# A transformer block on eight cores: the first token block's feed-forward layers as plain products, with the query, key and value weights written back from the ring

**Profile.** How to read it: one execution, slowest core, us unless ns; L and a number is a source line. 1 busy time by engine, 2 the same in 40 slices (tenths; PEclk the granted TensorE clock), 3 DMA queues, 4 the chain that set the end, 5 groups by cost and what they waited for, 6 DMA issues and landing times.

```text
span 5939.4 us, 95551 instructions; the slowest of 8 cores (5893.7 to 5939.4 us)
## 1 busy us (share of the span) xinstructions
PE 5017.1 (84%) x33922; PEld 3121.0 (53%) x33922; DVE 2281.6 (38%) x5615; ACT 1344.3 (23%) x3353; POOL 732.6 (12%) x1302
## 2 busy tenths in 40 slices
PE   5667897766766668888999989899899999999994
PEld 3333343455555423344688843344588864468852
DVE  3443223355555553222244423322244430455433
ACT  2211111232211100111564400011775530100000
POOL 1111222111010111222100001223000013000000
PEclk8888999878887889999999999999999999999997
DMA  7767999856666788999777798866333345767554
GB/s 151 146 138 147 165 169 213 191 162 176 174 173 161 177 213 189 200 179 197 158 164 170 166 176 209 245 191 217 95 97 96 97 118 152 235 216 229 152 151 158
DMA packets 406127, 1011.22 MB, mean 170 GB/s; under 512 B 45411, under 2 KB 74212, under 8 KB 383076
## 3 DMA queue, kind: packets, MB, share of 16 engines
q0 software_dynamic: 161632, 488.72, 41.1%
q1 hardware_dynamic: 244036, 516.39, 29.1%
HBM read 1093.01 MB, written 224.40 MB: 222 GB/s over the span
## 4 chain that ended last, share of the span: by engine, by line
PE 60%; DMA 23%; DVE 8%; issue 3%; ACT 3%; DVEq 2%; SPq 0%; POOL 0%; ACTq 0%; POOLq 0%
PE pb L846 20%; PE pb L802 12%; PE pb L882 10%; PE pb L772 10%; DMA w<-xf 8%; DMA w<-big 6%; PE pb L686 3%; PE pb L721 3%; DMA ring<-wo 3%; ACT tmp L1337 2%; DMA ring<-wq 2%; DMA ring<-w 2%; DMA ring<-wob 2%; DVE xf L948 1%; DMA big<-x 1%
## 5 line engine op out<-in xcount | busy, mean ns | idle before, releaser
L846 PE MATMUL pb<-big,ring 128*128 128x256 bf16 x14336 | 1832.5, 280 | 33.5 <-DVE big L1108 9.4
L846 PEld LDWEIGHTS pb<-big,ring 128*128 128x128 fp8e4 x14336 | 1435.4, 101 | 322.2 <-issue 48.9
L1337 ACT ACTIVATE tmp<-pb,eb_sb 128x64 bf16<-128x64 f32 (+4 forms) x2720 | 1003.1, 504 | 1481.0 <-DVE pb L1063 906.3
L772 PE MATMUL pb<-big,ring 128*128 128x512 bf16 x4224 | 984.4, 391 | 53.5 <-DMA ring<-wq 46.1
L802 PE MATMUL pb<-ring,big 128*128 128x512 bf16 x4096 | 935.6, 391 | 88.5 <-DMA ring<-wo 64.3
L686 PE MATMUL pb<-Vb,tmp 128*128 128x129 bf16 x4352 | 483.3, 225 | 466.4 <-ACT tmp L1337 275.9
L882 PE MATMUL pb<-ring,big 128*128 128x512 fp8e4 x3584 | 800.5, 387 | 86.5 <-DMA ring<-w 33.4
L802 PEld LDWEIGHTS pb<-ring,big 128*128 128x128 bf16 x4096 | 405.4, 100 | 612.5 <-issue 167.2
L772 PEld LDWEIGHTS pb<-big,ring 128*128 128x128 bf16 x4224 | 418.3, 100 | 565.9 <-issue 128.2
L686 PEld LDWEIGHTS pb<-Vb,tmp 128*128 128x128 bf16 x4352 | 348.0, 100 | 568.8 <-issue 520.3
L882 PEld LDWEIGHTS pb<-ring,big 128*128 128x128 bf16 x3584 | 354.6, 99 | 529.8 <-issue 126.2
(11 more groups left out here) (104 smaller groups left out, 2866.5 us busy)
## 6 DMA issues: line engine op xcount, KB each, us to landing
ring<-w SPq DMA_DIRECT2D x1344, 256.0 KB, 3.5
ring<-wq POOLq DMA_DIRECT2D x408, 256.0 KB, 12.4
ring<-wo POOLq DMA_DIRECT2D x256, 256.0 KB, 9.1
ring<-wob POOLq DMA_DIRECT2D x256, 256.0 KB, 5.3
w<-xf POOLq DMA_DIRECT2D x64, 896.0 KB, 6.6
xf<-x SPq DMA_DIRECT2D x50, 1024.0 KB, 11.0
wqb<-wq POOLq DMA_DIRECT2D x34, 1024.0 KB, 10.7
ring<-wqb POOLq DMA_DIRECT2D x136, 256.0 KB, 4.5
```

Source lines behind the costliest of these rows:

```text
L772: m = t.matmul(out, piece(n)[:, (c % 8) * 128:(c % 8 + 1) * 128], xn_moving(c), start=(c == 0), stop=(c == 31))
L846: m = t.matmul(half2(bk), piece8(n)[:, c * 128:(c + 1) * 128], op_moving(src, SLOT_OF[k], c), start=(c == 0 and k in (0, 1, 2, 6)), stop=( ...
L1337: m = s.activation(PT[:, g % 4, off:off + w], pb[S0 + g % 2][:, off:off + w], AF.Exp, bias=eb[:, col:col + 1], scale=SCALE)
```

**Starting point.**

| quantity | value |
|---|---|
| median of the runs | 6120.29 us (5947.66 and 6292.91) |
| profiled execution, its own time | 5940.93 us |
| its span in the trace, slowest core | 5939.4 us (cores 5893.7 to 5939.4) |
| mean granted clock of TensorE, by core | 0.929 to 0.937 |
| busy: PE, PEld, DVE, ACT, POOL | 84%, 53%, 38%, 23%, 12% |
| DMA, software queue q0 | 488.72 MB, 41.1% of 16 engines' span |
| DMA, hardware queue q1 | 516.39 MB, 29.1% of 16 engines' span |
| DMA share in slices of 100 us from 1200 to 2000 us | 0.54 to 0.68 |
| granted clock in the same slices | 0.78 to 0.86 |

**Computes.**

```python
x = hidden_states                       # (8, 2048, 4096) float32
# attention: 32 query heads of 128, one key and one value head, ALiBi, causal
qkv = layernorm(x) @ Wqkv               # 4096 x 4352
attn = softmax(q k^T * scale + alibi, causal) @ v
x = x + layernorm(attn @ Wo)            # 4096 x 4096
# feed-forward: weights are +1 where the mask is set, -1 elsewhere
h = relu(s0 * layernorm(x) @ sign(k0)) * 2
h = relu(s1 * ei(h) @ sign(k1)) * 2     # ei: the last fifth of the features times -4
y = s2 * ei(h) @ sign(k2)
x = x + layernorm(y)
```

**Change tried.** Block 0's feed-forward layers become plain products: TensorE takes the sign codes of a unit directly from SBUF, in tiles of 512 tokens ("plain_hidden", "plain_last"), and reads nothing of w8. VectorE makes all 96 units beside these three layers, with four buffers of raw bytes, four of codes and three of sums; codes (2 of the 7 matrices) and sums (5 of 7) are stored separately. The ring has no pieces for these layers. Each piece of "qkv" 0 is written from the ring to the bfloat16 copy before its place is loaded again, so "qkv" 1 and 2 read bfloat16; the 32 copies of the output weights run DRAM to DRAM beside the 96 units, so "wo" 1 reads bfloat16 too. ScalarE takes the plain layers' results for one half of the features, VectorE for the other, and ScalarE all of the last layer's.

```diff
+NPIECES = {(_k, _i): {"qkv": 136, "wo": 128}.get(_k, 112 if _i else 0)
+           for _k, _i in ORDER}
...
                         if n >= NS:
                             gw.wait_ge(sPc, n - NS + 1)
+                            if n - NS < BACK:
+                                gp.wait_ge(sWB[n % NS], 16 * back_count(n - NS))
...
+                ring_load(("qkv", 0))
+                ring_load(("wo", 0))
+                written_back(gp, BACK)
+                ring_load(("qkv", 1))
+                gp.wait_ge(sTr, 4 * (zrow(0, 1, 3) + 1))
+                for u in range(N_UNITS):
+                    if u == 2:
+                        gw.wait_ge(sPc, BASE["f1", 0])
+                    if u >= 4:
+                        gp.wait_ge(sMade, u - 3)
+                    gp.dma_start(out=raw(u).bitcast(U8), in_=k_h[u // 32][u % 32]
+                                 ).then_inc(sRaw[u % 4], 16)
+                    if u % 3 == 2:
+                        gp.dma_start(out=wob_h[u // 3], in_=wo_h[u // 3]
+                                     ).then_inc(sCpO, 16)
                 gp.wait_ge(sCpO, 16 * 32)
+                ring_load(("wo", 1))
...
+                def write_back(stage, p):
+                    dst = wqb_h[QKV_ORDER[p]]
+                    for q in range(4):
+                        n = BASE[stage] + 4 * p + q
+                        sy.wait_ge(sW[1][n % NS], 16 * LAND[n][1])
+                        sy.dma_start(out=dst[:, q * 1024:(q + 1) * 1024],
+                                     in_=piece(n)).then_inc(sWB[n % NS], 16)
...
+                for p in range(34):
+                    write_back(("qkv", 0), p)
+                    if p == 5:
+                        x_load(sy, (0, 1, 0))
...
+                code_store(sy, 0)
+                code_store(sy, 1)
+                for u in range(N_UNITS):
+                    made_store(sy, u)
+                    if u + 2 < N_UNITS:
+                        code_store(sy, u + 2)
...
+                                m = t.matmul(out, code8(u)[:, at:at + 128], mv,
+                                             start=(x == 0), stop=(x == 31))
+                                if o == 1 and x % 16 == 15:
+                                    m.then_inc(sUsed, 1)
...
+                                    m = t.matmul(
+                                        pb[b][:, :],
+                                        chunk0(0, c)[:, tl * 128:tl * 128 + 128],
+                                        code8(u)[:, at:at + 512],
+                                        start=(kq == 0 and x == 0),
+                                        stop=(kq == 7 and x == 3))
...
+                def codes(u):
+
+                    vw.wait_ge(sRaw[u % 4], 16 * (u // 4 + 1))
+                    if u == 0:
+                        vw.wait_ge(sTr, 4 * (zrow(1, 0, 3) + 1))
+                    if u >= 4:
+                        vw.wait_ge(sUsed, u - 3)
+                        vw.wait_ge(sCSt[u % 4], 16 * (u // 4))
+                    v.tensor_scalar(code(u), raw(u), 7, 0xB8B8B8B8,
+                                    ALU.logical_shift_left, ALU.bitwise_xor
+                                    ).then_inc(sCode, 1)
+
+                def unit_sums(u):
...
+                    if u >= 3:
+                        vw.wait_ge(sMSt[u % 3], 16 * (u // 3))
+                    v.tensor_tensor(o5[:, 0:5:2, :], r4[:, 1:4, :],
+                                    r4[:, 0:1, :].broadcast_to([128, 3, 256]),
+                                    ALU.bitwise_xor)
...
+                    v.scalar_tensor_tensor(o5[:, 2:4, :], o5[:, 2:4, :], 6,
+                                           r4[:, 2:4, :],
+                                           ALU.logical_shift_left, ALU.bitwise_xor
+                                           ).then_inc(sMade, 1)
```

More of the change, by code:

```diff
@@ L39 @@
 XN = 56 * KIB
-STG = 88 * KIB
+G0 = 80 * KIB
+Y0 = (40 * KIB, 48 * KIB, 88 * KIB, 96 * KIB)
+RAW = (32 * KIB, 36 * KIB, 71 * KIB, 75 * KIB)
+CODE = tuple((40 + 4 * n) * KIB for n in range(4))
+MADE = tuple((56 + 5 * n) * KIB for n in range(3))
 HP = 28 * KIB
@@ L121 @@
     BASE[_st], EVAB[_st], QB[_st], JB[_st] = _n, _ea, _q, _j3
-    _n += NPIECES[_st[0]]
+    _n += NPIECES[_st]
     _ea += NTILES.get(_st[0], 0)
-    _q += 16 if _st[0] in ("f1", "f2") else 0
-    _j3 += 4 if _st[0] == "f3" else 0
+    _q += 16 if _st[0] in ("f1", "f2") and _st[1] else 0
+    _j3 += 4 if _st[0] == "f3" and _st[1] else 0
 LNI = {(0, 0): 0}
@@ L164 @@
 for _st in ORDER:
-    for _m in range(NPIECES[_st[0]]):
+    for _m in range(NPIECES[_st]):
         _key = (1 if _st[0] in ("qkv", "wo") else 0, (BASE[_st] + _m) % NS)
@@ L232, in att_due @@
         return out
+    per = 14 if i == 1 else 4
     for j in range(n + ATT_TAIL):
         m = j * 890 // (n + ATT_TAIL)
-        out.setdefault((m // 4, m % 4), []).append(j)
+        out.setdefault((m // per, m % per), []).append(j)
     return out
@@ L357, in build_program @@
     sOUT = [[sem("sOUTS0"), sem("sOUTS1")], [sem("sOUTP0"), sem("sOUTP1")]]
-    sGR = [[sem("sGRS0"), sem("sGRS1")], [sem("sGRP0"), sem("sGRP1")]]
-    sGD = sem("sGD")
-    sGO = [sem("sGOS"), sem("sGOP")]
+    sWB = [sem(f"sWB{n}") for n in range(NS)]
+    sRaw = [sem(f"sRaw{n}") for n in range(4)]
+    sCode = sem("sCode")
+    sUsed = sem("sUsed")
+    sMade = sem("sMade")
+    sCSt = [sem(f"sCSt{n}") for n in range(4)]
+    sMSt = [sem(f"sMSt{n}") for n in range(3)]
+    sE0 = sem("sE0")
+    sE1 = sem("sE1")
+    sY0 = sem("sY0")
+    sL0 = sem("sL0")
     sCpO = sem("sCpO")
-    sCpQ = sem("sCpQ")
+    sHalf = sem("sHalf")
     ring8 = ring[:, :].bitcast(F8)
@@ L458, in wait_ge, with w8_unit, code_store, made_store @@
                 self.e.wait_ge(s, v)
[L460 to L464, removed]
+    def w8_unit(u, lo, hi):
         n, uu = u // 32, u % 32
         if n < 2:
-            dst = w8_h[n][(uu // 2) * 7:(uu // 2) * 7 + 7]
+            rows = w8_h[n][(uu // 2) * 7:(uu // 2) * 7 + 7]
         else:
-            dst = w8_h[n].rearrange("(j k q) p f -> j k q p f", j=4, k=7)[
+            rows = w8_h[n].rearrange("(j k q) p f -> j k q p f", j=4, k=7)[
                 uu // 8, :, (uu % 8) // 2]
[L471 to L482, removed]
+        at = (uu % 2) * 1024
+        return rows[lo:hi, :, at:at + 1024].rearrange("k p f -> p k f")
+    def code_store(e, u):
+        e.wait_ge(sCode, u + 1)
+        e.dma_start(out=w8_unit(u, 5, 7),
+                    in_=code(u)[:, 0:512].bitcast(U8).rearrange(
+                        "p (k f) -> p k f", k=2)).then_inc(sCSt[u % 4], 16)
+    def made_store(e, u):
+        e.wait_ge(sMade, u + 1)
+        e.dma_start(out=w8_unit(u, 0, 5),
+                    in_=made(u).bitcast(U8).rearrange("p (k f) -> p k f", k=5)
+                    ).then_inc(sMSt[u % 3], 16)
+    def all_stored(e):
+        for n in range(4):
+            e.wait_ge(sCSt[n], 16 * (N_UNITS // 4))
+        for n in range(3):
+            e.wait_ge(sMSt[n], 16 * (N_UNITS // 3))
+    def written_back(e, count):
+        for n in range(NS):
+            last = max(x for x in range(count) if x % NS == n)
+            e.wait_ge(sWB[n], 16 * back_count(last))
     def x_load(e, use):
@@ L551, in _, with ring_load @@
                 gw = Once(gp)
-                def ring_load(stage, early):
+                def ring_load(stage):
                     kind, i = stage
-                    for m in range(NPIECES[kind]):
+                    for m in range(NPIECES[stage]):
                         n = BASE[stage] + m
@@ L575, in _ @@
[L575 to L589, removed]
@@ L656, in _ @@
                     for use in uses:
-                        if use not in X_POOL:
+                        if use not in X_POOL and use != (2, 0, 0):
                             x_load(sy, use)
@@ new lines, in plain_last @@
+                def plain_last():
+                    for j in range(4):
+                        for kq in range(8):
+                            u = 64 + 8 * j + kq
+                            tw.wait_ge(sCode, u + 1)
+                            for b in range(8):
+                                o, tl = b // 4, b % 4
+                                if kq == 0:
+                                    bank(b)
+                                for x in range(4):
+                                    r, ch = x // 2, x % 2
+                                    c = 16 * r + 2 * kq + ch
+                                    at = PLACE[r][o] * 1024 + ch * 512
+                                    if j == 0 and b == 0:
+                                        plain_ready(1, c)
+                                    m = t.matmul(
[4 more added lines that the diff above has]
+                                        stop=(kq == 7 and x == 3))
+                                if b == 7:
+                                    m.then_inc(sUsed, 1)
+                                elif kq == 7:
+                                    m.then_inc(sL0, 1)
```

(103 more changed lines are left out.)

212 lines of the change are left out of this document (119 added, 93 removed).

**Predicted.** It took weight making, not TensorE, to bound the first block's feed-forward layers. Savings of 320, 75, 60, about 40 and nothing summed to 495 us, giving a predicted 5450 us, range 5360 to 5610 us.

**Outcome.** Change in run time: -11.1%.

The changed kernel is faster: the ratio of its time to that of the kernel before is 0.889 (95% interval 0.8875 to 0.8902).

A forecast was written before the change was run, and what follows sets the result against it.

The forecast's parts named there:

- Bound by the making of weights: First block's feed-forward layers, 1152 us: weight making, not TensorE, binds; 17.4 us per unit, load, work and store in sequence.
- Plain layers 830 us, 320 saved: First block's three feed-forward layers: 716 us of matmuls, 92 us of attention, 22 us of waits; 830 us, 320 us saved.
- Matmuls of 512 columns: Plain layers of the first block: 3072 matmuls at 0.233 us each (984.4/4224), 716 us.
- the 92 us: Plain layers of the first block: attention's estimated addition, 832 products at 0.111 us.
- 22 us of waits: Plain layers of the first block: waits added to matmuls and attention to reach 830 us.
- First query, key and value stage 408 us, 75 saved: First such stage, 489 us: without units bound by transfers, 136 pieces with write-back, 408 us; 75 us saved.
- an estimate of 0.9 us: First query, key and value stage: estimated cost of the write-back per piece, 136 times.
- the 2.1 us of the load: First query, key and value stage: load time per piece, from 270 us for 128 in the stage after it.
- Second query, key and value stage 60 us saved: Second such stage, 329 us: needs 253 us of matmuls, half the bytes read, no units; 60 us saved.
- The next output stage and the third query stage: These two stages pass from loads of 2.1 us a piece to cheap ones: about 40 us saved.
- Later copies vanish where TensorE is already dense: nothing: Beside the second block: later copies vanish where TensorE is already dense, so nothing is saved.
- The rival, a unit still at 15 us in all three layers: Plain layers: units held by a common queue, layers 1440 us, kernel about 6060 us; slower kernel given 0.02.

**Why the prediction came out right in direction and short in size.**

The main cause: in the kernel before, VectorE stood waiting for the store of each weight unit, 277 of 800 us in the first block's first two feed-forward layers, with 441 us of its own work beside that, and since it works in order, the attention's masks and so ScalarE and TensorE stood behind it. The change lets units overlap and takes away bytes that would have filled the DMA engines next. The block's three feed-forward layers went from 1163 to 822 us, 341 of the 656 us saved; all of it lies in the first two, the third takes 260 us in both. Two things were varied, and each takes back a part of the gain:

- Depth. With one buffer of sums in place of three the changed kernel took 5507 us (5286 with three), and with three buffers of raw bytes in place of four 5695 us. The old layers with a second buffer of sums took 650 us in place of 910 for the first two (the plain ones take 550), though that kernel as a whole took 6061 us, since the ring had to be shortened to make room.
- Less traffic. The old layers with the second buffer ended at a DMA share of 0.93 and TensorE 82% busy; the plain ones run at 0.87 and 99%. With 322 dead loads of 256 KB beside the 96 units, about what the plain layers do without, the kernel took 5506 us; but these loads stood in the queue of the stores, so how much of the 220 us is traffic is not shown.

The rest of the savings: without units beside it the first query, key and value stage took 363 us in place of 489, the second 248 in place of 318, and the stages that had read float32 or run beside its copies gave the other 119 us.

The clock is a part of the same cause. At a mean granted clock of 0.81, with TensorE waiting some 5 us again and again, a matmul of 256 columns was busy for 0.144 us (448.9 us for 3119 of them); in the next block's first two layers, with attention between the products as well and a clock of 1.00, it was 0.127 us (404.7 us for 3183). Over the 3584 of these two layers that is an estimated 60 us. From the totals it is 100 us: TensorE was busy for 598 us of the two layers, against 393 us for 3584 matmuls at 0.110 us, which they take where nothing lies between them, and 105 us of attention. As TensorE was idle for a third of the time, it isn't shown how much of this lengthened the layers.

Point by point:

- "Bound by the making of weights", with load, work and store one after another: right for work and store. The loads were not in that chain, as none of VectorE's waits was for one. Of the 17.4 us of a unit 6.0 were VectorE at the store and 9.6 its own work, which is the unit's operations, attention, and the results of the seven products.
- Plain layers 830 us, 320 saved: 822 us, 341 saved (the start of the count differs by 11 us). Three of its terms were off and cancelled, so that 830 came so near is in part luck. Matmuls of 512 columns were priced at 0.233 us, a mean over the whole span with its slow-clock stretches; they took 0.216 us (48.36 us for 224), 53 us less for 3072. Attention took more than the 92 us: the first two layers last 552 us, and less 442 us of products and a wait of 5 us that is 105 us. The 92 us had counted only the 832 products with V; 226 products of queries and keys and 128 transposes run there too. And what the sum had as 22 us of waits came to about 54: those 5 us; 29 us in the third layer for codes whose bytes came late; 9 us before the next stage's first matmul (1768 us), as that stage's loads are issued only when the last copy has landed (1757.8 us); and some 10 us of the third layer that no wait in the trace accounts for.
- First query, key and value stage 408 us, 75 saved: one of the two steps that failed by most. It took 363 us, and 126 us were saved. It is bound by transfers, as said (DMA share 1.04), but a piece with its write-back costs 2.67 us, not 3.0. The term that was mis-sized is the write-back, an estimate of 0.9 us that no row stood behind: without it this stage took 289 us, 2.12 us per piece, so the 2.1 us of the load was near, and the write-back added about 0.55 us. (The 2.12 us is an upper bound for a load, as TensorE was never idle between 100 and 340 us.) That each ring place also waits for its write-back is contained in this. Six of the 51 us are arithmetic: 489 less 408 is 81, not 75.
- Second query, key and value stage 60 us saved: 70. It took 248 us in all, less than the 253 us at which its products alone had been priced by the slow-clock mean.
- The next output stage and the third query stage, both turned to bfloat16 weights, 40 us saved: 67. The prediction gives no working for the 40. What the kernel before shows is that TensorE's waits for loads came with a mean granted clock of 0.85 and 0.95 in the first two stretches of 100 us of the output stage.
- "Later copies vanish where TensorE is already dense: nothing": the other step that failed by most. 50 us were saved there, 48 of them in the third feed-forward layer of block 1 (243 to 195 us). TensorE was dense in that block's first two layers (busy for 99% at a DMA share of 0.74). In the third it was busy for 85% at a share of 0.94, and 29.8 us of waits ended with loads into the ring. With 34 copies put back beside that layer and the end of the one before, it took 230 us again.
- The rival, a unit still at 15 us in all three layers, did not come, but it was a fair one: one input buffer fewer gave 13.3 us per unit in the first two layers.

So the sum, 495 us, missed 161, and the measured time came out 74 us below the range: 51 in the first stage, 50 from the later copies, 27 in the two stages that turned to bfloat16, 21 in the layers, 10 in the second stage and 2 elsewhere. All six errors have one sign. The products were priced by a mean over stretches that had a lowered clock in them, the write-back by an estimate without a row, and one saving was put at nothing on the ground of a dense TensorE, which held for two of that block's three layers.

What stays open: how the 341 us divide isn't settled, as depth and traffic were never varied in one frame. The old form with depth had a shorter ring, the dead loads shared the stores' queue, and a third difference, that VectorE takes out far fewer results in the plain layers (busy for 398 us with 64 units, against 497 us with 52), was not varied at all.

**What to carry to other kernels.**

A wait for a store in an in-order engine costs what stands behind it, not what it guards: look at the engine's waits for a releaser that the waiting instruction has nothing to do with, and give that buffer one more place before anything else. Then ask which resource is next: here the old layers with a second buffer stood at a DMA share of 0.93, 100 us above the time that the plain layers reached. Price matmuls and transfers from a stage in which nothing else waits, and look for savings in each stage that a removed transfer ran beside, the last one too.

**What the runs showed of the hardware.**

- Over 800 us in which TensorE was busy for 66% and stood for some 5 us again and again, its mean granted clock was 0.81, a mean of stretches at 1.2 and 2.4 GHz, and a matmul of 256 columns was busy for 0.144 us. In the next block's first two layers, with the same kinds of products and TensorE busy for 99%, the clock was 1.00 and it was 0.127 us.
- A DMA share of 1.0 is not a cliff. The third plain layer ran at 1.01 and took about 260 us, against 221 us at 0.84, where the copies were taken away; the first query stage ran at 1.04 with TensorE 80% busy.
- A copy of 1 MB out, DRAM to DRAM with a cast from float32, costs about 7 us of all sixteen DMA engines: taking away some 19 of them per 500 us lowered the share from 0.87 to 0.59 (0.28 times 500 us over 19), a little under the 8.5 us that four cast loads of 256 KB took in the first stage without the write-back, which bounds their cost from above (289 us for 136).
